# Four convolution layers on Trainium2: head inside the diagonal layer, two units loaded late, edge columns from a tile of their own, loads issued by ScalarE

### What is the reference?

```python
x = x + _L0_conv_ref(_gn(x), ...)   # 3x3, reflect padding, weights mixed from 3 experts by
                                    # softmax(mean(_gn(x)) @ fc_w.T + fc_b), per image
x = x + _L1_conv_ref(_gn(x), ...)   # 3x3, circular, by FFT
x = x + _L2_conv_ref(_gn(x), ...)   # 3x3, circular, by FFT
x = x + _L3_conv_ref(_gn(x), ...)   # 5 taps on the diagonal of a 5x5 filter, zero padding
```

### What was edited?

- Three stage slots become five: slot 15 stands for 18, and slots 6 and 7 are used once each, in turns 12 and 13. `TURN_STAGE` gives the stage of every turn; turn 2 takes that of turn 0.
- Raw unit 14 is loaded into slot 18, and raw units 5 to 13 into slots 6 to 14.
- Raw units 5 and 6 of the next image are read in layer 2 into slots 20 and 21 for their statistics alone ("peek"), and loaded again at the start of layer 0 into slots 6 and 7, each after the store that used the slot. Loads of the diagonal layer are 9 instead of 11.
- The columns that the edge matmuls read are copied by VectorE into a tile (`edge_taps`), on which `edge_kept` is signalled; the edge matmuls come after half 21. GpSimd's loads wait for `edge_kept`.
- Mean, variance and logits of the head come after halves 29, 30 and 31; the flat product of the diagonal layer comes before half 0.
- ScalarE issues the loads in layers 2 and 0; the first image's loads are shared by SyncE and GpSimd.

The diff, cut to its core (SyncE has the same edits of its row helpers as GpSimd):

```diff
...
 SLOTS = 25
-RAW_SLOTS = (20, 21, 22, 23, 24, *range(6, UNITS), 19)
-FIRST_SLOTS = (5, 4, 3, *(16, 17, 18) * 4)
+RAW_SLOTS = (20, 21, 22, 23, 24, *range(6, UNITS - 1), 18, 19)
+FIRST_SLOTS = (5, 4, 3, *(16, 17, 15) * 4)
 PAD = 4
...
 CAPTURE_SLOTS = (21, 22, 19)
-STAGE_SLOTS = (16, 17, 18)
+STAGE_SLOTS = (16, 17, 15, 6, 7)
 STAGES = len(STAGE_SLOTS)
-EARLY = (0, 1, 2, 3, 4)
+TURN_STAGE = (0, 1, 0, 2, 1, 0, 2, 1, 0, 2, 1, 0, 3, 4, 1, 2)
+LATE = (5, 6)
+PEEKED = (5, 6)
+PEEK_SLOTS = (20, 21)
+PEEK_AT = ((2, 0), (2, 2))
+EARLY = (4, 2, 3, 0, 1)
 EARLY_AT = (1, 3, 5, 7, 9)
-ARRIVAL = (15, 14, 13, 12, 11, 10, 9, 8, 7, 6, 5)
+ARRIVAL = (15, 14, 13, 12, 11, 10, 9, 8, 7)
+MEAN_AFTER, VARIANCE_AFTER, LOGITS_AFTER, FLAT_AFTER = 29, 30, 31, 31
 BUFS = 4
...
 DIAGONAL_COLS = 8 * Q
-EDGE_AFTER = 7
+EDGE_AFTER = 21
+EDGE_TAPS = 6
 EDGE_COLS = 4 * UNITS + len(SEAM_REPLACES)
...
         raw_stats = sb("raw_stats", [P, UNITS, K, 6])
+        edge_taps = stats
         raw_mean = sb("raw_mean", [P, 1])
...
         def stage_rows(turn):
-            return slot_run(STAGE_SLOTS[turn % STAGES])[:, 0:K * W]
+            return slot_run(STAGE_SLOTS[TURN_STAGE[turn]])[:, 0:K * W]
+
+        def first_lower(img, u):
+            return img * (LAYERS * HALVES) - HALVES + (2 * ORDER.index(FIRST_SLOTS[u] - 1) + 2)
         def padded_level(img, layer, units):
-            return img * UNITS + (UNITS if layer == 0 and units > len(EARLY) else units)
+            if layer > 0:
+                return img * UNITS + units
+            return img * UNITS + (len(EARLY) if units <= len(EARLY) else UNITS - 1 if units == LATE[1] else UNITS)
...
                 sp.dma_start(dram_unit(out, img, ORDER[turn]),
-                             stage_rows(turn)).then_inc(x_out[turn % STAGES], DMA)
+                             stage_rows(turn)).then_inc(x_out[TURN_STAGE[turn]], DMA)
...
             sp.wait_ge(filled, 1)
+            for u in (*EARLY, *LATE):
+                sp.dma_start(slot_run(native(0, u)), dram_unit(x, 0, u)).then_inc(raw_in[u], DMA)
             sp.dma_start(group_avg[:, :, :], averages).then_inc(consts_in, DMA)
...
             sp.dma_start(eye_dg[:, :], eye_diagonal).then_inc(wide_in, DMA)
+            sp.wait_ge(padded[0], UNITS - 2)
             for u in range(RING):
...
-                level = pool.to_reg(following * (LAYERS * HALVES) - HALVES + (2 * ORDER.index(FIRST_SLOTS[u] - 1) + 2))
+                level = pool.to_reg(first_lower(following, u))
                 pool.wait_ge(filled, 1)
...
             pool.wait_ge(filled, 1)
+            for u in ARRIVAL:
+                pool.dma_start(slot_run(native(0, u)), dram_unit(x, 0, u)).then_inc(raw_in[u], DMA)
             for u in (*EARLY, *ARRIVAL):
-                pool.dma_start(slot_run(native(0, u)), dram_unit(x, 0, u)).then_inc(raw_in[u], DMA)
-            for u in EARLY:
                 reflect_raw(0, u)
...
                 next_rows(0, 0, u)
-            for u in ARRIVAL:
+            for u in LATE:
                 reflect_raw(0, u)
...
                     for u in range(UNITS):
+                        if layer == 0 and u in (1, 2):
+                            with pool.If(img > 0):
+                                reflect_raw(img, LATE[u - 1])
                         if u + RING < UNITS - 1:
...
                                 capture(img, 1)
-                        if layer == 2 and u in EARLY_AT:
-                            with pool.If(img < N_IMG - 1):
-                                load_after(img, EARLY[EARLY_AT.index(u)], 1, HALVES - 1)
                         if layer == 2 and u - 4 in EARLY_AT:
...
                     level_unit(img, n, u)
-                    if n == 2:
+                    if n in (2, 3):
                         with pool.If(img < N_IMG - 1):
-                            load_after(img, ARRIVAL[0], LAST - 1, HALVES - 1)
+                            load_after(img, ARRIVAL[n - 2], LAST - 1, HALVES - 1)
                 with pool.If(img < N_IMG - 1):
...
                     pool.wait_ge(filled, 1)
-                    pool.wait_ge(edge_conv, level)
-                    for i, u in enumerate(ARRIVAL[1:]):
+                    pool.wait_ge(edge_kept, level)
+                    for i, u in enumerate(ARRIVAL[2:]):
                         load_after(img, u, LAST, 2 * ORDER.index(native(0, u) - 1) + 1)
-                        if i >= 2:
-                            reflect_raw(img + 1, ARRIVAL[i - 2])
-                    for u in range(RING):
-                        first_rows(img + 1, u)
+                        if i >= 1:
+                            reflect_raw(img + 1, ARRIVAL[i - 1])
+                    first_rows(img + 1, 0)
+                    first_rows(img + 1, 1)
+                    first_rows(img + 1, 2)
                     for u in ARRIVAL[-3:]:
...
                 return stage_rows(turn)[:, first * W:(first + n) * W]
+
+            def load_next(img, u):
+
+                following = nc.s_assert_within(img + 1, 1, N_IMG - 1, skip_runtime_bounds_check_because="only images before the last come here")
+                act.dma_start(slot_run(native(0, u)), dram_unit(x, following, u)).then_inc(raw_in[u], DMA)
+
+            def peek_next(img, j):
+
+                following = nc.s_assert_within(img + 1, 1, N_IMG - 1, skip_runtime_bounds_check_because="only images before the last come here")
+                level = act.to_reg(conv_level(img, 0, HALVES - 1))
+                act.wait_ge(filled, 1)
+                act.wait_ge(conv_done, level)
+                act.dma_start(slot_run(PEEK_SLOTS[j]), dram_unit(x, following, PEEKED[j])).then_inc(peeked[j], DMA)
+
+            def load_over_peek(img, u, j):
+
+                level = act.to_reg(raw_stats_level(img + 1, 2 * j + 1))
+                act.wait_ge(filled, 1)
+                act.wait_ge(raw_stats_done, level)
+                load_next(img, u)
+
+            def load_late(img, u):
+
+                b = STAGE_SLOTS.index(native(0, u))
+                level = act.to_reg(img * (out_uses(b) * DMA))
+                act.wait_ge(filled, 1)
+                act.wait_ge(x_out[b], level)
+                act.dma_start(slot_run(native(0, u)), dram_unit(x, img, u)).then_inc(raw_in[u], DMA)
+
+            def load_after(img, u, layer, n):
+
+                level = act.to_reg(conv_level(img, layer, n))
+                act.wait_ge(filled, 1)
+                act.wait_ge(conv_done, level)
+                load_next(img, u)
...
                     for n in range(HALVES):
+                        if layer == 0 and n in (0, 3):
+                            with act.If(img > 0):
+                                load_late(img, LATE[n // 3])
+                        if (layer, n / 2) in PEEK_AT:
+                            with act.If(img < N_IMG - 1):
+                                peek_next(img, PEEK_AT.index((layer, n // 2)))
+                        if layer == 2 and n / 2 in EARLY_AT:
+                            early = EARLY[EARLY_AT.index(n // 2)]
+                            with act.If(img < N_IMG - 1):
+                                if native(0, early) in PEEK_SLOTS:
+                                    load_over_peek(img, early, PEEK_SLOTS.index(native(0, early)))
+                                else:
+                                    load_after(img, early, 1, HALVES - 1)
                         evict_half(img, layer, n)
...
                     turn = n // 2
-                    if n % 2 == 0 and turn >= STAGES:
-                        level = act.to_reg(img * (out_uses(turn % STAGES) * DMA) + turn // STAGES * DMA)
+                    if n % 2 == 0:
+                        b = TURN_STAGE[turn]
+                        uses = TURN_STAGE[:turn].count(b)
+                        if uses > 0:
+                            level = act.to_reg(img * (out_uses(b) * DMA) + uses * DMA)
+                            act.wait_ge(filled, 1)
+                            act.wait_ge(x_out[b], level)
+                        else:
+                            with act.If(img > 0):
+                                level = act.to_reg(img * (out_uses(b) * DMA))
+                                act.wait_ge(filled, 1)
+                                act.wait_ge(x_out[b], level)
+                    if n == 2 * TURN_STAGE.index(2):
+                        level = act.to_reg(img + 1)
                         act.wait_ge(filled, 1)
-                        act.wait_ge(x_out[turn % STAGES], level)
-                    elif n % 2 == 0:
-                        with act.If(img > 0):
-                            level = act.to_reg(img * (out_uses(turn % STAGES) * DMA))
-                            act.wait_ge(filled, 1)
-                            act.wait_ge(x_out[turn % STAGES], level)
+                        act.wait_ge(edge_kept, level)
                     out_half(img, n)
...
                 raw_statistics(u, native(0, u))
+
+            def peek_statistics(img, j):
+
```

(34 more changed lines are left out.)

### What does the profiler show before the change?

The page is one execution under the profiler, slowest core; times in us unless marked ns, Lnnn a source line. Parts: engine busy times, 40 slices in busy tenths (PEclk is TensorE's granted clock), DMA queues, the critical chain, the costliest instruction groups (busy, mean ns, idle before and its releaser), DMA issues.

```text
span 3177.6 us, 121345 instructions
## 1 busy us (share of the span) xinstructions
PE 2803.5 (88%) x51470; PEld 1260.5 (40%) x51470; DVE 1487.9 (47%) x2696; ACT 1161.1 (37%) x1147; POOL 684.2 (22%) x2122
## 2 busy tenths in 40 slices
PE   0999979999799996999879998799987999889998
PEld 0254423355235442354324543234432345323443
DVE  5544445544445444554345544454544545345441
ACT  0433333433334233343333333333343333433334
POOL 2222212212122121221212222222121221222211
PEclk9999999999999998999999999999999999999998
DMA  7766498774977658777597785976768667787645
GB/s 269 211 185 185 159 353 209 196 195 161 334 194 205 191 178 329 191 203 206 191 312 187 183 224 207 297 188 178 221 249 265 184 182 200 289 244 187 168 125 214
DMA packets 115288, 687.17 MB, mean 216 GB/s; under 512 B 30976, under 2 KB 31616, under 8 KB 34048
## 3 DMA queue, kind: packets, MB, share of 16 engines
q0 software_dynamic: 56320, 339.54, 35.9%
q1 hardware_dynamic: 58368, 339.40, 35.0%
HBM read 136.95 MB, written 134.49 MB: 85 GB/s over the span
## 4 chain that ended last, share of the span: by engine, by line
PE 79%; DMA 11%; DVE 3%; issue 3%; ACT 2%; POOL 1%; SPq 1%; DVEq 0%; another core or an unknown queue 0%; POOLq 0%; ACTq 0%
PE psum L867 69%; PE psum L896 9%; DMA image<-x 6%; DMA out<-image 4%; DMA image<-image 1%; ACT image L543 1%; DVE stats L652 1%; ACT image L519 1%; PE psum L913 0%; POOL root L372 0%; SPq L278 0%; DVE raw_stats L622 0%; PE psum L979 0%; DVE agg L710 0%; DVE square_w L746 0%
## 5 line engine op out<-in xcount | busy, mean ns | idle before, releaser
L867 PE MATMUL psum<-image,square_w 64*32 64x512 f32 x40960 | 2262.7, 599 | 52.2 <-DVE square_w L746 43.0
L867 PEld LDWEIGHTS psum<-image,square_w 64*32 64x32 f32 x40960 | 1034.0, 107 | 1242.8 <-issue 1172.0
L527 ACT ACTIVATE image<-psum,square_offset 128x1024 f32<-128x1024 f32 x720 | 803.1, 1115 | 1459.6 <-PE psum L867 1290.1
L639 DVE BATCH_NORM_STATS2 stats<-image 128x6 f32<-128x512 f32 x720 | 499.5, 694 | 1035.6 <-ACT image L527 1029.4
L896 PE MATMUL psum<-image,diagonal_w 64*32 64x512 f32 x8192 | 489.7, 615 | 109.2 <-ACT image L543 78.9
L411 POOL DMA_DIRECT2D image<-image x360 | 177.7, 494 | 1524.4 <-PE psum L867 860.3
L640 DVE BATCH_NORM_STATS2 stats<-image 128x6 f32<-128x512 f32 x720 | 487.1, 677 | 0.0
L622 DVE BATCH_NORM_STATS2 raw_stats<-image 128x6 f32<-128x512 f32 x512 | 315.4, 680 | 326.6 <-DMA image<-x 313.3
L543 ACT ACTIVATE image<-psum,offset 128x1024 f32<-128x1024 f32 x232 | 250.7, 1112 | 369.0 <-PE psum L896 178.7
L896 PEld LDWEIGHTS psum<-image,diagonal_w 64*32 64x32 f32 x8192 | 171.4, 109 | 400.0 <-issue 220.3
L413 POOL DMA_DIRECT2D image<-image x360 | 176.4, 490 | 20.4 <-issue 18.2
(11 more groups left out here) (88 smaller groups left out, 582.2 us busy)
## 6 DMA issues: line engine op xcount, KB each, us to landing
image<-image SPq DMA_DIRECT2D x752, 259.0 KB, 5.2
image<-image POOLq DMA_DIRECT2D x744, 259.0 KB, 5.2
image<-x POOLq DMA_DIRECT2D x128, 1036.0 KB, 12.5
out<-image SPq DMA_DIRECT2D x128, 1024.0 KB, 12.2
image<-image SPq DMA_DIRECT2D x16, 194.2 KB, 5.5
image<-image POOLq DMA_DIRECT2D x16, 194.2 KB, 4.2
image<-image POOLq DMA_DIRECT2D x32, 64.8 KB, 4.5
image<-image SPq DMA_DIRECT2D x16, 64.8 KB, 6.0
```

Of the source, the lines that this page charges most:

```text
L527: nc.scalar.activation(image[:, u, 2 * m:2 * m + 2, at:at + W], psum[:, n % 4, :, :], ACT.Identity, bias=square_offset[:, :], scale=1.0).t ...
L639: nc.vector.bn_stats(stats[:, u, 2 * m, :], image[:, u, 2 * m, at:at + W])
L867: last = nc.tensor.matmul(psum[Q * cg:Q * cg + Q, n % 4, h, :], *p[t], start=(t == 0), stop=(t == taps(layer) - 1), tile_position=(SIDE * ...
```

### How fast was the old version?

| | |
|---|---|
| time, median of 3 (lowest, highest) | 3170.92 us (3166.57, 3175.3) |
| profiled execution, its own time | 3179.69 us |
| its span | 3177.6 us |
| TensorE busy (PE) | 2803.5 us, 88% |
| VectorE, ScalarE, GpSimd busy | 47%, 37%, 22% |
| mean granted TensorE clock | 0.96 |
| TensorE idle before L984 (head, mean), of that the longest wait, at the start | 83.0 us, 66.1 us |
| TensorE idle before L896 (diagonal layer) for ScalarE's eviction | 78.9 us |
| TensorE idle before L958 (head, offset) for the weights | 43.6 us |
| DMA: unit load, unit store, row shift, median to landing | 12.5, 12.2, 5.2 us |

### What did the forecast say?

Near an image's end, full DMA engines were taken to bound most of the diagonal layer, then TensorE stood nearly idle for last loads, statistics and head. 75 + 37 + 3 - 8 - 7 = 100 us gave 3071 us, 8 in 10 between 3045 and 3108.

### Did it help?

Change in run time: +1.2%.

The changed kernel takes 3215.8 us (median of 4, 3204.71 to 3217.41), the kernel before 3170.73 us beside it (4 runs). The ratio is 1.0116, 95% interval 1.0097 to 1.0136: slower by 1.2%. The profiled execution took 3204.71 us, the lowest of the four, with a span of 3202.9 us, 25.3 us above the 3177.6 us of before.

The account below looks back on a forecast made before the run.

Parts of the forecast that it names:

- The late loads, "about 1 us a boundary, 7 us": Start of layer 0: late loads must land and be shifted before units 4 and 5, competing with last stores; cost 7 us.
- Two more megabytes an image in layer 2 cost little.: Layer 2: 2 MB more loads an image cost little; no figure given and no term in the sum.
- Two queues and a new order for the first loads give perhaps 3.: Start of the kernel, first image's loads: two queues and a new order gain perhaps 3 us.
- The diagonal layer, 76.2 to 65.5 us.: Diagonal layer: fewer loads, earlier start, own slots for turns 12 and 13 save 10.7 us at seven boundaries, 75 us.
- The head, its mean, variance and logits down from 6.3 to 1.5 us.: Head, put between the last halves: gains 4.8 us seven times and 3 at the end, 37 us; weight mixing stays.
- The strongest way to the other side: Each layer 0 after the first: late loads queue behind last stores, TensorE stands 18 us, about 3200 us; slower 0.04.
- 75 + 37, less 8: Diagonal layer gains 75 us, head 37; turn 2 waiting for turn 0's store costs about 1 us an image, 8 us.

### Why was the prediction wrong?

The forecast was 3071 us and faster; the changed kernel took 3215.8 us where the kernel before took 3170.73, and is slower by 1.2%. **The main cause is that the two units loaded late into slots 6 and 7 run beside the row shifts of layer 0.** With the late loads left out alone (the kernel then lacks this part of its input) it took 3151.8 us, ratio to the kernel before 0.9928 instead of 1.0116, and layer 0 of images 1 to 7 fell from 96.4 us to 88.8 (89.6 in the kernel before).

**The late loads, "about 1 us a boundary, 7 us".** This step failed most. The forecast allowed 1 us a boundary for the two units to land and be shifted. In the profiled execution layer 0 became 47 us longer in seven images, 35 of them standstill and 12 matmuls at a lower granted clock (0.94 instead of 0.97; 0.50 in the 4 us behind the stop of image 5). The forecast looked at whether the late units come in time for themselves, at units 4 and 5. TensorE stopped at unit 3 in all seven images, 43.0 us together, for a row shift of SyncE that has nothing to do with these units: it took 11.3 to 16.1 us to land where 5.3 to 8.6 us were enough without the late loads. The load's latency was weighed, and what it does to its neighbours was not. Nor were the late units quite in time: the second was there 24.3 to 27.9 us into the layer, and with 1.1 us until its shift is issued and the median of 5.2 us to land that makes 30.6 to 34.2 us, where unit 5 would begin at about 30. By this estimate up to 4 us of a wait at unit 5 lay hidden behind the stop at unit 3. Both late loads issued together left layer 0 at 96.6 us, so it is not a matter of when the second one starts. Whether the same late loads in GpSimd's queue would have cost less was not run.

The Trainium skill, "DMA: Bandwidth & Descriptors", section "Queues, rings and completion order", says that each DMA engine goes round between the queues that have work, a packet at a time. The trace agrees in so far as all three queues were served in the same 6 us: ScalarE's had 44.1% of the engines, SyncE's 30.8% and GpSimd's 22.3%, and the shifts sit in the latter two. The turn by packets itself no run here shows.

**"Two more megabytes an image in layer 2 cost little."** Wrong: layer 2 grew from 118.8 to 123.3 us, 32 us in seven images. Without the extra loads (and so without their part of the statistics) it took 121.3 us, and with the remaining five loads issued by GpSimd again besides 119.0 us. So a little under half is the traffic. The rest came with ScalarE issuing the loads, which the forecast gave no price at all; queue and place in the program were changed back together, so which of the two it is stays open. As the shifts of layer 2 have some 14 us to land (two units of 6.9 us), a shift of 5.2 us has room, and one of 11.2 to 11.8 us, the medians of three crowded stretches of layer 2 of image 0, has hardly any. That this makes TensorE's gaps is argued and not shown: the profile names no transfer in front of them.

**"Two queues and a new order for the first loads give perhaps 3."** Wrong in sign: the start, until the first head's weights are ready, became 20.7 us longer. The diff moved seven loads ahead of the constants in SyncE's queue, and VectorE asks for the constants before its first statistics. It began at 46.61 us instead of 13.07. With the constants issued first alone the kernel took 3188.55 us, ratio 1.0038, and the first head came 17.4 us earlier. Both lines stood in the code to be read; the order of waits on VectorE was not followed.

**The diagonal layer, 76.2 to 65.5 us.** Right in direction, too large: 70.3 us in the image that was read. ScalarE's evictions still waited for stores in its middle, where the DMA engines are as full as before (share 1.02 at 424 GB/s); TensorE's waits for the evictions fell from 78.9 to 32.2 us. And the edge products, moved to a later place, brought a stop of 2.98 us where it was 0.41; the profile puts it to "issue", and its cause is open. From half 22 on the layer ran without a wait, as forecast for its last turns.

**The head, its mean, variance and logits down from 6.3 to 1.5 us.** Right and somewhat better: from the last half of the diagonal layer to layer 0 it takes 5.4 us instead of 11.3, nearly all of it the wait of 4.56 us for the mixed weights, which the forecast left in the open. In the last image the stage became 4.3 us shorter, 3 was forecast. Layer and head together gained 75 us of the forecast 104 (75 + 37, less 8 because turn 2 takes the stage slot of turn 0 again; of that last cost the image that was read shows nothing, as TensorE ran its first 27.89 us without a gap).

**The strongest way to the other side**, late loads behind the last stores with 18 us of standstill in each layer 0, named the right place. The standstill was 3.8 to 9.0 us, and it alone would not have turned the sum of the two traces: 71 + 4 us gained, less 47, leaves 28 us to the good. Layer 2 (32) and the start (21) turned it. With all three edits at once (no late loads, no extra loads in layer 2, the constants issued first) the kernel took 3108.08 us, ratio 0.9780 (0.9755 to 0.9805), so the rest of the change does gain, 67 us by the medians, while parts of the loading are left out.

### What carries over to other kernels?

A load moved out of a crowded stretch is paid where it goes: look there for the transfer with the least slack (here a shift of three units ahead), and ask how long it takes with the bulk load beside it, not only whether the moved load is in time. When first loads are reordered, follow each consumer's first wait through the new order of the queue, small constants included. Try bulk loads in the queue of the transfers that must not be held up, issued behind them, before you give them a queue of their own: here that took layer 2 from 121.3 to 119.0 us, though queue and place were changed together. And count a stop of TensorE at more than its length: here 35 us of standstill came with 12 us of slower matmuls.

### What did the runs show of the hardware?

Transfers that shared the DMA engines with a bulk load took much longer: a row shift at one place of layer 0 landed after 11.3 to 16.1 us with late loads of a megabyte beside it and after 5.3 to 8.6 us without them. The issuing queue may matter too. The same five loads of a megabyte in layer 2 cost 2.3 us of TensorE's time a layer when ScalarE issued them beside the shifts, and almost nothing when GpSimd issued them behind its shifts (121.3 against 119.0 us; 118.8 in the kernel before). The run does not part the queue from the place in the program. The Trainium skill, "DMA: Bandwidth & Descriptors", section "Issuing engines are not separate DMA queues", says that DMAs of all engines run on the same 16 DMA engines and interleave, so that issuing from several saves only the time of issuing. The traces agree in that it bought no bandwidth: of the 10 us stretches between 1443 and 1503 us, most of them in layer 2 of image 3, the fullest had 273 GB/s in the kernel before and 270 GB/s with ScalarE's queue at work.

The granted clock fell behind a stop of TensorE. After 9 us with 0.2 us of work it was 0.50 for 4 us, where it had been 1.00 in the 8 us before the stop; over layer 0 of images 1 to 7 the mean was 0.94 with the stops and 0.97 without them, and the same matmuls took 88.3 and 86.3 us.

Full DMA engines are not one rate. In the diagonal layer, with loads and stores, a share of 1.02 went with 424 GB/s; in layer 2, with loads and shifts from SBUF to SBUF, a share of 1.03 went with 254 GB/s. By the bytes a second alone the engines would have passed for 40% idle there.
